# Bias rows of q, k and v as float32r high and low passes, and an earlier place for batch 1's statistics

### What does this kernel compute?

```python
xn = layer_norm(x, norm_g, norm_b)
q = (xn @ Wq + bq).reshape(B, T, H, dh)
k = (xn @ Wk + bk).reshape(B, T, H, dh)
v = (xn @ Wv + bv).reshape(B, T, H, dh)
q = softmax(q, axis=-1)
k = softmax(k, axis=1)
ctx = einsum('bnhd,bnhl->bhdl', k, v)
y = einsum('bnhd,bhdl->bnhl', q, ctx).reshape(B, T, D)
scale, shift = split(silu(emb) @ emb_W + emb_b, 2, axis=-1)
h = layer_norm(y, sn_g, sn_b) * (1.0 + scale) + shift
return x + gate_msa * (silu(h) @ out_W + out_b)
```

### Which lines change?

The float32 bias products become float32r products of a high and a low half; ScalarE makes the high halves and a float32r identity, VectorE and GpSimd the low halves. In each row the weight now comes first and the bias second. There are eight filler products instead of seven. Batch 1's statistics move ahead of the split of batch 0's x on VectorE, and on ScalarE their moments move ahead of the high half of v's weight.

```diff
--- before.py
+++ after.py
@@ -61,12 +61,16 @@
         gate_bc = sb("gate_bc", [P, B, D])
         ident = sb("ident", [P, P])
         ones = sb("ones", [P, P])
-        inv_row = sb("inv_row", [1, P])
+        inv_row = sb("inv_row", [1, P], F32R)
+        bqv_hi = sb("bqv_hi", [1, 2, D], F32R)
+        bqv_lo = sb("bqv_lo", [1, 2, D], F32R)
         head_mask = sb("head_mask", [P, HC, W])
         minus_half = sb("minus_half", [P, T])
         eps_c = sb("eps_c", [P, 1])
         coef = sb("coef", [P, C])
-        bk_part = sb("bk_part", [P, C])
+        ident_r = sb("ident_r", [P, P], F32R)
+        bk_hi = sb("bk_hi", [P, C], F32R)
+        bk_lo = sb("bk_lo", [P, C], F32R)
         tanh_c = sb("tanh_c", [P, C, B])
         silu_c2 = sb("silu_c2", [P, C, B])
         emb_o = sb("emb_o", [P, 2 * C, B])
...
@@ -231,22 +237,29 @@
                                                   xhat[:, t, c * P:(c + 1) * P], ident[:, :])
                 ins.then_inc(xt_mm, 1)
 
-            def row_bias(k, dst):
-
-                mm(dst, inv_row[:, :], bqv_row[:, k, :], start=True, stop=False)
-
-            def row_bias_k():
-                for c in range(C):
-                    mm(ps_t[:, 0, c * P:(c + 1) * P], bk_part[:, c:c + 1].to_broadcast([P, P]),
-                       ident[:, :], start=(c == 0), stop=False)
-
             def row_weight(n, dst):
 
                 pe.wait_ge(w_in[n], 16)
                 for c in range(C):
-                    ins = mm(dst, coef[:, c:c + 1].to_broadcast([P, P]), w_raw[n][:, c, :],
+                    mm(dst, coef[:, c:c + 1].to_broadcast([P, P]), w_raw[n][:, c, :], start=(c == 0), stop=False)
+
+            def row_bias(n, k, dst):
+
+                pe.wait_ge(row_in, 16)
+                pe.wait_ge(inv_done, 1)
+                pe.wait_ge(bqv_lo_done, 1)
+                mm(dst, inv_row[:, :], bqv_hi[:, k, :], start=False, stop=False)
+                mm(dst, inv_row[:, :], bqv_lo[:, k, :], start=False, stop=True).then_inc(u_mm[n], 1)
+
+            def row_bias_k(dst):
+                pe.wait_ge(ident_r_done, 1)
+                pe.wait_ge(bk_lo_done, 1)
+                for c in range(C):
+                    cols = slice(c * P, (c + 1) * P)
+                    mm(dst[:, cols], bk_hi[:, c:c + 1].to_broadcast([P, P]), ident_r[:, :], start=False, stop=False)
+                    ins = mm(dst[:, cols], bk_lo[:, c:c + 1].to_broadcast([P, P]), ident_r[:, :],
                              start=False, stop=(c == C - 1))
-                ins.then_inc(u_mm[n], 1)
+                ins.then_inc(u_mm["k"], 1)
 
             def project_k0_hi():
 
@@ -415,20 +428,17 @@
                             lambda c: s_lo[:, L, c, toks], "o").then_inc(o_mm, 1)
 
             pe.wait_ge(ones_done, 1)
-            keep_busy(7)
-            pe.wait_ge(bk_done, 1)
-            pe.wait_ge(ident_done, 2)
-            row_bias_k()
+            keep_busy(8)
             pe.wait_ge(coef_done, 2)
             row_weight("k", ps_t[:, 0, :])
+            row_bias_k(ps_t[:, 0, :])
+            pe.wait_ge(ident_done, 2)
             transpose_x(0)
-            pe.wait_ge(row_in, 16)
-            pe.wait_ge(inv_done, 1)
-            row_bias(1, ps_y[:, 0, 0:D])
             row_weight("v", ps_y[:, 0, 0:D])
+            row_bias("v", 1, ps_y[:, 0, 0:D])
             project_k0_hi()
-            row_bias(0, ps_y[:, 1, 0:D])
             row_weight("q", ps_y[:, 1, 0:D])
+            row_bias("q", 0, ps_y[:, 1, 0:D])
             project_k0_lo()
             pe.wait_ge(silu_c_done, 1)
             pe.wait_ge(emb_in, 16)
@@ -642,18 +652,21 @@
             dve.wait_ge(tanh_c_done, 1)
             dve.scalar_tensor_tensor(out=silu_c2[:, :, :], in0=tanh_c[:, :, :], scalar=1.0, in1=cond_v,
                                      op0=ALU.add, op1=ALU.mult).then_inc(silu_c_done, 1)
+            dve.wait_ge(bk_hi_done, 1)
+            dve.scalar_tensor_tensor(out=bk_lo[:, :], in0=bk_v, scalar=1.0 / D, in1=bk_hi[:, :].bitcast(F32),
+                                     op0=ALU.mult, op1=ALU.subtract).then_inc(bk_lo_done, 1)
             dve.wait_ge(rstd1_done, 1)
             for t in range(T):
                 dve.tensor_scalar(xhat[:, t, :], x_all[:, 0, t, :], mv1[:, 0, t, 0:1], rstd1[:, 0, t:t + 1],
                                   ALU.subtract, ALU.mult).then_inc(xhat0_done, 1)
             weight_full("k", ps_t[:, 0, :])
+            stats_x(1)
             split_x(0)
             for c in range(C):
                 dve.wait_ge(w_hi_done["k"], c + 1)
                 dve.tensor_tensor(w_lo["k"][:, c, :], w_f["k"][:, c, :], w_hi["k"][:, c, :].bitcast(F32),
                                   ALU.subtract).then_inc(w_lo_done["k"], 1)
             weight_full("v", ps_y[:, 0, 0:D])
-            stats_x(1)
             weight_full("q", ps_y[:, 1, 0:D])
             weight_lo("v")
             k_max(0)
@@ -836,16 +849,21 @@
             act.dma_start(bqv_row[:, :, :], bqv).then_inc(row_in, 16)
 
             nc.scalar.preload_act_table(ACT.Exp)
+            act.wait_ge(ident_done, 2)
+            nc.scalar.activation(ident_r[:, :], ident[:, :], ACT.Identity).then_inc(ident_r_done, 1)
             act.wait_ge(vec_in, 16)
+            nc.scalar.activation(bk_hi[:, :], bk_v, ACT.Identity, scale=1.0 / D).then_inc(bk_hi_done, 1)
             nc.scalar.activation(tanh_c[:, :, :], cond_v, ACT.Tanh, scale=0.5).then_inc(tanh_c_done, 1)
+            act.wait_ge(row_in, 16)
+            nc.scalar.activation(bqv_hi[:, :, :], bqv_row[:, :, :], ACT.Identity).then_inc(bqv_hi_done, 1)
             for c in range(C):
                 act.wait_ge(w_f_done["k"], c + 1)
                 nc.scalar.activation(w_hi["k"][:, c, :], w_f["k"][:, c, :], ACT.Identity).then_inc(w_hi_done["k"], 1)
                 if c == 0:
                     hi_x(0)
-            weight_hi("v")
             act.wait_ge(eps_done, 1)
             moments_x(1)
+            weight_hi("v")
             weight_hi("q")
             exp_k(0)
             copy_v(0)
@@ -970,7 +988,7 @@
             nc.gpsimd.memset(minus_half[:, :], -0.5).then_inc(half_done, 1)
             nc.gpsimd.memset(eps_c[:, :], EPS).then_inc(eps_done, 1)
             nc.gpsimd.memset(ident[:, :], 0.0).then_inc(ident_done, 1)
-            nc.gpsimd.memset(inv_row[:, :], 1.0 / D).then_inc(inv_done, 1)
+            nc.gpsimd.memset(inv_row[:, :].bitcast(F32), 1.0 / D).then_inc(inv_done, 1)
             pool.wait_ge(ident_done, 1)
             nc.gpsimd.affine_select(out=ident[:, :], in_=ident[:, :], compare_op=ALU.not_equal, fill=1.0, base=0,
                                     pattern=[[-1, P]], channel_multiplier=1).then_inc(ident_done, 1)
@@ -982,7 +1000,6 @@
                                         channel_multiplier=sign).then_inc(mask_done, 1)
                 pool.wait_ge(mask_done, n + 2)
             pool.wait_ge(vec_in, 16)
-            nc.gpsimd.tensor_scalar(bk_part[:, :], bk_v, 1.0 / D, None, ALU.mult).then_inc(bk_done, 1)
             for c in range(C):
                 nc.gpsimd.tensor_scalar(coef[:, c:c + 1], b_v[:, c:c + 1], g_v[:, c:c + 1], 1.0 / D, ALU.subtract,
                                         ALU.mult).then_inc(coef_done, 1)
@@ -990,6 +1007,9 @@
             power_x(0)
             for h in range(C):
                 nc.gpsimd.tensor_copy(ctx_bd[:, h, :, DH:W], head_mask[:, :, DH:W]).then_inc(den_done, 1)
+            pool.wait_ge(bqv_hi_done, 1)
+            nc.gpsimd.tensor_tensor(bqv_lo[:, :, :], bqv_row[:, :, :], bqv_hi[:, :, :].bitcast(F32),
+                                    ALU.subtract).then_inc(bqv_lo_done, 1)
             power_x(1)
             normalise_x(1)
             power_x(2)
```

More of the change, by code:

```diff
@@ L137, in linear_attention_block @@
         ident_done, mask_done, den_done = sem("ident_done"), sem("mask_done"), sem("den_done")
-        coef_done, bk_done = sem("coef_done"), sem("bk_done")
+        coef_done, ident_r_done = sem("coef_done"), sem("ident_r_done")
+        bk_hi_done, bk_lo_done = sem("bk_hi_done"), sem("bk_lo_done")
+        bqv_hi_done, bqv_lo_done = sem("bqv_hi_done"), sem("bqv_lo_done")
         u_mm = {n: sem(f"u{n}_mm") for n in "qkv"}
```

### What does the profiler show before the change?

How to read it: one execution, slowest core, us unless ns; L and a number is a source line. 1 busy time by engine, 2 the same in 40 slices (tenths; PEclk the granted TensorE clock), 3 DMA queues, 4 the chain that set the end, 5 groups by cost and what they waited for, 6 DMA issues and landing times.

```text
span 91.1 us, 2069 instructions
## 1 busy us (share of the span) xinstructions
PE 85.9 (94%) x690; PEld 83.4 (92%) x690; DVE 70.4 (77%) x178; ACT 54.8 (60%) x153; POOL 59.3 (65%) x103
## 2 busy tenths in 40 slices
PE   5999999999999999999999999999999999999920
PEld 5987799999999999999999999999999898999910
DVE  0356999679997599899979969596949719999870
ACT  2405246928736977977997694848484499249200
POOL 6450055396995898299499658499839900879970
PEclk9999999999999999999999999999999999999999
DMA  2999998000000000000000000003000300000566
GB/s 21 310 328 324 348 428 362 24 0 0 0 4 0 11 0 0 0 4 0 0 7 0 0 0 0 7 0 115 0 0 0 115 11 4 0 0 9 221 252 209
DMA packets 4188, 7.09 MB, mean 78 GB/s; under 512 B 465, under 2 KB 1873, under 8 KB 4050
## 3 DMA queue, kind: packets, MB, share of 16 engines
q1 hardware_dynamic: 3744, 6.69, 20.9%
q10 hardware_dynamic: 434, 0.28, 1.0%
HBM read 4.87 MB, written 2.10 MB: 76 GB/s over the span
## 4 chain that ended last, share of the span: by engine, by line
PE 71%; POOL 14%; issue 9%; POOLq 1%; ACT 1%; ACTq 0%
PE ps_y L374 6%; PE ps_y L361 6%; POOL x_all L963 6%; PE ps_v L291 5%; PE ps_v L295 5%; PE ps_v L293 5%; PE ps_x L230 4%; PE ps_k L217 4%; PE ps_k L284 3%; PE ps_k L281 3%; PE ps_k L282 3%; PE ps_q L295 3%; PE ps_q L293 3%; PE ps_q L291 3%; PE ps_t L331 3%
## 5 line engine op out<-in xcount | busy, mean ns | idle before, releaser
L918 POOL TENSOR_SCALAR xhat<-x_all,rstd,nmr 128x256 f32<-128x256 f32 x14 | 8.1, 585 | 7.1 <-PE ps_x L230 6.9
L908 POOL TENSOR_TENSOR rstd<-ve,minus_half 128x2 f32<-128x2 f32 x8 | 5.6, 695 | 8.8 <-ACT nm L766 8.6
L956 POOL TENSOR_TENSOR x_all<-x_all,gob 128x512 f32<-128x512 f32 x8 | 10.2, 1281 | 0.6
L963 POOL TENSOR_TENSOR x_all<-o_g,x_all 128x512 f32<-128x512 f32 x7 | 8.8, 1286 | 0.5 <-DVE o_g L594 0.5
L374 PE MATMUL ps_y<-ctx_bd,eq 128*128 128x136 f32 x64 | 8.8, 281 | 0.1
L495 DVE BATCH_NORM_STATS2 st<-x_all 128x6 f32<-128x256 f32 x16 | 5.9, 412 | 3.7 <-DMA x_all<-in_x 3.7
L507 DVE SCALAR_TENSOR_TENSOR xt_lo<-ps_x,xt_hi 128x512 fp32r<-128x512 f32 x8 | 5.5, 692 | 3.6 <-ACT xt_hi L736 3.6
L374 PEld LDWEIGHTS ps_y<-ctx_bd,eq 128*128 128x128 f32 x64 | 8.0, 191 | 0.3 <-issue 0.3
L945 POOL TENSOR_SCALAR yhat<-y,rstd,nmr 128x256 f32<-128x256 f32 x14 | 7.7, 556 | 0.7
L281 PE MATMUL ps_k<-xt_hi,wk_hi 128*128 128x256 f32 x28 | 7.9, 304 | 0.0
L534 DVE TENSOR_REDUCE qmax<-ps_q 128x32 f32<-128x512 f32 x8 | 5.4, 675 | 3.2 <-PE ps_q L295 3.2
(11 more groups left out here) (166 smaller groups left out, 280.7 us busy)
## 6 DMA issues: line engine op xcount, KB each, us to landing
out<-x_all SPq DMA_DIRECT2D x7, 256.0 KB, 2.0
x_all<-in_x SPq DMA_DIRECT2D x1, 1024.0 KB, 8.8
gate_bc<-in_cond SPq DMA_DIRECT2D x1, 1024.0 KB, 10.0
x_all<-in_x SPq DMA_DIRECT2D x2, 256.0 KB, 3.9
emb_sb<-in_emb_W SPq DMA_DIRECT2D x1, 512.0 KB, 5.7
x_all<-in_x SPq DMA_DIRECT2D x1, 512.0 KB, 6.0
wk_raw<-in_Wk SPq DMA_DIRECT2D x1, 256.0 KB, 3.1
wv_raw<-in_Wv SPq DMA_DIRECT2D x1, 256.0 KB, 4.6
```

Of the source, the lines that this page charges most:

```text
L918: ins = nc.gpsimd.tensor_scalar(xhat[:, t, :], x_all[:, b, t, :], rstd1[:, b, t:t + 1], nmr1[:, b, t:t + 1], ALU.mult, ALU.add)
L956: nc.gpsimd.tensor_tensor(x_all[:, b, :, :], x_all[:, b, :, :], gob[:, :].unsqueeze(1).to_broadcast([P, T, D]), ALU.add).then_inc(xres_don ...
L963: nc.gpsimd.tensor_tensor(x_all[:, b, :, :], o_g[:, b % 4, :, :], x_all[:, b, :, :], ALU.add).then_inc(res_done, 1)
```

### How fast was the old version?

| what | value |
| --- | --- |
| time, median of 3 (range) | 92.75 us (92.58 to 92.77) |
| the profiled execution: its time, its span | 92.86 us, 91.1 us |
| TensorE matmuls busy | 85.9 us (94%) x690 |
| VectorE, ScalarE, GpSimd busy | 70.4, 54.8, 59.3 us |
| chain that ended last | TensorE 71%, GpSimd 14%, issue 9% |
| waits of TensorE's matmuls, whole span | one, 1.0 us, for the ones tile at the start |
| four float32 transposes of 128 columns, from 7.04 us, in the chain | 0.44 us |
| batch 0's xt_hi ends, xt_lo ends | 8.49 us, 9.22 us |
| granted TensorE clock, 1 to 8 us | 1.00 |

### What was predicted before the run?

TensorE was taken to bound the kernel: k row about unchanged, v's saving lost to the split, q's 0.38 us less up to 0.3, plus 0.1 or so if k came earlier, gaining about 0.2; predicted 92.55 us, range 92.2 to 92.95.

### What happened to the run time?

The edit cost 0.67% of the run time.

The changed kernel took 93.25 us (median of 8 runs) against 92.6 us for the kernel before; the ratio is 1.0067, with a 95% interval of 1.0042 to 1.0092. It is slower by about 0.6 us.

What follows compares the result with a forecast made beforehand.

Steps and rivals of the forecast that it cites:

- So the sum is over its stream, plus any new gap: Whole kernel: TensorE bounds it almost from the first microsecond, so the forecast adds TensorE's work and any new gap.
- ScalarE, GpSimd and VectorE have slack: Behind the q saving: these engines have slack, and TensorE carries the gain to the end, about 0.2 us.
- The k row: TensorE's early k weight and bias products, with an eighth filler ahead: end near 7.0 us, at best 0.2 earlier.
- The v and q bias rows: TensorE's v and q bias products: 0.62 us each become two passes of 0.12, 0.38 saved each.
- The v saving: 0.38 us at v's bias, not kept: statistics delay the split to 9.65, leaving a gap of about half a microsecond.
- The way to the slower side: k row: 128-column passes take 0.2 us or more, row 0.4 late, kernel 92.95 us; slower by over 0.2%: chance 0.19.
- the 0.2 us forecast: Whole kernel: the gain TensorE was to carry to the end, about 0.2 us.

### Why was the prediction wrong?

The main cause: GpSimd's new subtraction of one row (1x512, 1.34 us, from 5.91 us) ran beside VectorE's normalisation of batch 0's x and held its second instruction, 0.41 us before, for 1.36 us. x hat ended at 7.41 us instead of 6.57, and TensorE, which had waited for nothing before, stood 0.9 us. With that instruction alone added to the kernel before, its result unused, the kernel took 93.34 us (ratio 1.0083); with it only moved behind x hat in the changed kernel, the ratio fell from 1.0067 (1.0042 to 1.0092) to 1.001 (0.9988 to 1.0033). With batch 1's statistics put back in their old place instead, it stayed at 1.0063.

The page "SBUF — State Buffer" of the Trainium skill, section "Who interferes with whom", has this as a rule: VectorE's second port pair is shared with GpSimd, a `tensor_scalar` can use both pairs if its operands allow it, and whichever engine issues first holds the shared pair for the whole instruction while the other fully blocks. The traces agree in the main. In all three kernels where the two ran side by side the held normalisation ended 0.15 to 0.16 us after GpSimd's instruction, and the first normalisation, begun before it, kept its 0.41 to 0.42 us. The same section says that a VectorE instruction with at most one input from SBUF does not contend outside the two-port modes; w_f of k, with one input from SBUF and one from PSUM, kept its 0.87 us beside the subtraction once that was moved behind x hat. "Fully" is more than the records show: 0.15 us is less than the 0.41 that a normalisation needs, so some of its work lay inside GpSimd's recorded time, or that recorded time ends late. Nor did GpSimd lose the 0.22 us that it ran beside the first normalisation: it took 1.34 us there and 1.27 when moved. That the port is what blocks was not measured here; that VectorE's instruction is held until GpSimd's is nearly over was.

The steps of the prediction:

- "So the sum is over its stream, plus any new gap": the stream is TensorE's, and the only new gap that was counted is one at the split. This is the step that failed. The new subtraction on GpSimd, ahead of the transposes, was given no term and no reason why it needed none; that ScalarE, GpSimd and VectorE have slack was said of what comes behind the q row. What mattered was not GpSimd's idle time but which VectorE instruction its new work would overlap. x hat had ended at 6.57 us and the transposes began at 6.88, so x hat had 0.3 us of slack; it came 0.84 later, and TensorE stood 0.9 us for it.
- The k row would end near 7.0 us, at best 0.2 earlier, with its four 128-column float32r passes at 0.06 to 0.12 us each. The passes took 0.11 each at the later pace. The row ended at 6.67 in the changed kernel, and it was worth nothing there, as the transposes then waited for x hat. But the same instructions ended at 6.10 with the statistics put back, at 7.45 with the subtraction moved, and at 7.09 with both: how long TensorE's early slow pace lasts moved it by over a microsecond, and a forecast to 0.2 us was finer than that.
- The v and q bias rows would save 0.38 us each. From the first transpose to the first product of the conditioning TensorE took 4.87 us (7.55 to 12.42) where it had taken 5.23 (6.88 to 12.11): 0.36 us for both rows, 0.18 each, half of what was forecast. Bias and weight together did go from 1.68 to 1.30 us in the chain, but the four passes behind each row went from about 0.48 to 0.67, which gave half of it back. Why is open.
- The v saving would be lost to the split, behind the statistics. In the changed kernel it was not: the split ended at 9.71 us and TensorE came at 9.98, and with the statistics put back alone the ratio was 1.0063, no better. With the subtraction moved, and x hat early again, the mechanism did appear, as a wait of 0.27 us instead of half a microsecond.
- The way to the slower side, 128-column float32r passes at 0.2 us or more each and the k row 0.4 us late, did not happen in the changed kernel. In the execution profiled with the subtraction moved it looks as if it had, with passes 0.21 us apart and the row's end at 7.45, but there the early pace did it: from 7.01 us on the same passes came 0.11 apart.

The sum by the two traces: transposes 0.67 us later, the rows 0.36 shorter, so the conditioning begins 0.31 later and the span ends 0.3 later (91.4 against 91.1). The medians differ by 0.65. The profiled execution of the kernel before took 92.86 us, near the slow end of its runs, 92.34 to 92.95, while the changed kernel's lie mostly at 93.07 to 93.28. The likely reason is the pace at which TensorE starts. Early on each pass takes twice as long as later, although the granted clock reads 1.00, the 2.4 GHz level, from the start, so that only the passes show it. What this slow stretch is was not measured. The moment at which it ends differs from execution to execution. With the statistics put back, the k weight's float32 passes came 0.22 us apart from 4.89 us on, and the k bias's 0.11; in the kernel before, the former were still 0.43 us apart at 6.60; with the subtraction moved, the k bias's passes were still 0.21 us apart at 6.9 (from 7.01 on, 0.11):

```profile
5.36 0.41 PE L259 MATMUL ps_t<-ident_r,bk_hi 128*128 128x128 f32 x1
5.60 0.28 PE L260 MATMUL ps_t<-ident_r,bk_lo 128*128 128x128 f32 x1
5.71 0.27 PE L259 MATMUL ps_t<-ident_r,bk_hi 128*128 128x128 f32 x1
5.83 0.27 PE L260 MATMUL ps_t<-ident_r,bk_lo 128*128 128x128 f32 x1
```

```profile
6.22 0.67 PE L259 MATMUL ps_t<-ident_r,bk_hi 128*128 128x128 f32 x1
6.69 0.41 PE L260 MATMUL ps_t<-ident_r,bk_lo 128*128 128x128 f32 x1
6.90 0.41 PE L259 MATMUL ps_t<-ident_r,bk_hi 128*128 128x128 f32 x1
7.12 0.33 PE L260 MATMUL ps_t<-ident_r,bk_lo 128*128 128x128 f32 x1
```

These are TensorE's timelines of those two kernels, in that order. A kernel whose prologue TensorE bounds should be faster when the pace rises early, while one that waits for x hat gains nothing from it: with the statistics put back the k row ended 0.57 us earlier than in the changed kernel, and TensorE only waited 1.3 us for x hat instead of 0.9. The spreads fit, though of few executions: 0.6 us for the kernel before and 1.1 for the one with the subtraction moved, but 0.2 for the kernel before with the added GpSimd instruction and 0.3 for the changed one with the statistics put back. The changed kernel's own is 0.2 but for one execution at 93.68 us. That the kernel before profits in this way in its faster executions was not seen in a trace of one.

So the float32r rows were worth something small: with the subtraction and the statistics both moved the ratio is 0.9983 (0.9964 to 1.0002), 0.16 us that the runs cannot tell from nothing. That this is near the 0.2 us forecast is no support for the forecast: it had both rows saving 0.76 us and the split taking back more than half of that, while in this kernel the rows save half as much and nothing waits for the split.

### What carries over to other kernels?

Before work is put on an idle GpSimd, look in the trace for what VectorE does at that time: a GpSimd instruction may hold a VectorE one until it is nearly over itself, even one that works on a single partition. One row of 512 elements on one partition took 1.34 us here and held an instruction on 128 partitions. If the VectorE instruction is on the path to the first matmuls, let the GpSimd one wait until it is done, and check that what reads the GpSimd result comes later still. Where slack is claimed for an engine, name the instruction that will use it and its neighbours, not the share of idle time.

### What did the runs show that had not been expected?

- A VectorE instruction held by a GpSimd one: the normalisation took 0.41 us alone, 1.36 us when GpSimd's subtraction of 1.34 us began 0.14 us ahead of it, and 1.13 us beside a subtraction of 1.11 us. The product of w_f, reading PSUM, stayed at 0.87 us beside it. Nor does every GpSimd instruction do it: in the kernel before, two short copies (128x8, 0.33 us together, from 5.76 us) ran on into the first normalisation, and it took its 0.41 us.
- A 128-column float32r pass costs as much as a 256-column one: 0.11 us from start to start, against 0.12 for one of the kernel before (four in 0.48 us). Halving the columns bought nothing.
- The end of TensorE's slow stretch moved between executions, from before 4.9 us to about 7.0 us, with the filler products starting at 1.04 or 1.05 us in each, while the granted clock reads 1.00 throughout. The page "TensorE: Matmul & The Clock Gate" of the Trainium skill, section "What's actually happening", says that the transition point varies from run to run, by ±500 ns. The traces agree that it varies if this stretch is that transition, but here by some 2 us.
